# Gate and up of the 64-channel shared block in one 128-column stationary, and the turn of the combine weights one unit later

## Chip, cores and metric

One core of one Trainium2 chip. The metric is the device time of one execution in microseconds (us). Engines are named as the profile names them: PE is TensorE (PEld its weight loads), ACT ScalarE, DVE VectorE, POOL GpSimd, SP the engine that issues the DMAs.

## What is computed

A small vision transformer block for 16 images of 37 tokens (592 tokens, 192 channels): patch embedding with positions, attention with L1-normalised queries and keys, and a mixture of experts with 16 routed experts of 96 inner channels and a shared expert of 192. The change is in the last part:

```python
def _forward(x, ...):
    idx, w = _route(x, router_w, router_b, corr_bias)      # 2 of 4 groups, then 4 of 16 experts
    c = (one_hot(idx, E) * w[..., None]).sum(1)            # combine weights, one per token and expert
    h = silu(einsum('th,ehi->tei', x, gWg) + gbg) * (einsum('th,ehi->tei', x, gWu) + gbu)
    out_e = einsum('tei,eih->teh', h, gWd) + gbd
    moe_out = einsum('te,teh->th', c, out_e)
    hs = silu(x @ sWg + sbg) * (x @ sWu + sbu)             # shared expert, 192 inner channels
    return moe_out + hs @ sWd + sbd
```

## The kernel before

All inner channels stand in one row of 1728 (192 shared, then 16 x 96 routed), cut into 14 blocks m of at most 128. Block 0 has 128 shared channels, block 1 the other 64, blocks 2 to 13 have 128 routed ones each. Tokens are cut into two parts j of 256 and 336. A unit u is one block with one part; there are 28. Their order (`UNITS`) is blocks 0 to 4 with the first part (units 0 to 4), blocks 0 to 4 with the second (units 5 to 9), then block by block with both parts. So the 64-channel block is unit 1 (256 tokens) and unit 6 (336 tokens).

Weights and tokens are each split into a high and a low part in a rounded format, so that one product of 192 input channels is five matmuls (`product`): hi, lo, hi over the first 128 input channels, hi, lo over the rest. A unit has a `gate` (five matmuls into bank `u % 2` of PSUM) and an `up` (five into bank `2 + u % 2`). ScalarE makes sigmoid(gate + bias) (`sigmoid`, L703), VectorE multiplies it with gate + bias (`gated`, L1079), and the product with up + bias is made in one of two ways: by VectorE from PSUM (`times_up`, L1089), or, for the units in `BY_POOL` (6 to 12), by ScalarE copying up out of PSUM (`copy_up`, L719) and GpSimd multiplying (L926). These units are those during which VectorE also computes the routing.

The order of the work is written out by hand, one `for step in range(STEPS)` loop for each engine, with waits on semaphores. Step u does unit u. Two waits matter here: `gate(u)` waits until `gated(u - 2)` has read its bank, and `up(u)` until the copy or product of unit u - 2 has read its own.

The routing stands in the same loops. VectorE takes the scores before `gated(7)` (`take_scores`, `group_scores`, `compare_groups`, L1109 to L1129), GpSimd makes the group masks (L844 to L857), VectorE chooses the experts after `gated(9)` and makes the combine weights after `gated(10)` (L1137 to L1152). At step `ROUTE_AT - 1` TensorE turns them to rows (`turn_combine`, L535, five transposes), ScalarE copies the rows to SBUF (L779, L780), SP stores them to DRAM (L325) and loads them back broadcast over the channels of each block (L329, 24 DMAs); GpSimd then multiplies each block with its weights (`weigh`, L837). From step `ROUTE_AT` on TensorE mixes in the second matrix of each block (`down`, L562, ten matmuls for a block, two a tile), at the earliest `down(m)` at step `ROUTE_AT + m`, all accumulating in banks 4 to 6 to the end. `down` of the shared blocks needs no weights; block 1's also reads the combine rows, which carry the biases.

Of the kernel before, what the change touches and what calls it, by code (L numbers as in the profile page):

```python
# [32 lines left out]
PARTS = [(0, 2 * 128), (2 * 128, T - 2 * 128)]  # L33
# [14 lines left out]
def rows_of(m):  # L48
    return BLOCKS[m][1]
# [14 lines left out]
CHUNK = 2  # L64
# [13 lines left out]
FIRST_SPLITS = 6  # L78
# [52 lines left out]
def tower(nc, patches, patch_w_in, small, x_w, moe_w, down_w, down_b, spread, out):  # L131
# [6 lines left out]
    with ExitStack() as ctx:  # L138
        def sb(name, shape, t=f32):
            return ctx.enter_context(nc.sbuf_tensor(name, shape, t))  # L140

        def sem(name):
            return ctx.enter_context(nc.semaphore(name))
# [59 lines left out]

        sig_g = sb("sig_g", [128, S_SLOTS, PART_MAX])
        up_b = sb("up_b", [128, UP_SLOTS, PART_MAX])

        hid = sb("hid", [128, BLOCK_SLOTS, T])

# [56 lines left out]
        s_sig, s_gated, s_prod, s_hid = sem("s_sig"), sem("s_gated"), sem("s_prod"), sem("s_hid")  # L265
        s_hid_late = sem("s_hid_late")
        s_up_copied, s_prod_pool = sem("s_up_copied"), sem("s_prod_pool")
        s_block_down = sem("s_block_down")
        s_down, s_out_tok = sem("s_down"), sem("s_out_tok")
        s_stored = sem("s_stored")  # L270
# [76 lines left out]
        def _(pe):  # L347
# [149 lines left out]
            def hidden(u, at, bank, done):  # L497

                m, j = UNITS[u]
                a, n = PARTS[j]  # L500
                r = rows_of(m)
                at *= r
                hi, lo = moe_hi[:, m % MOE_SLOTS, :], moe_lo[:, m % MOE_SLOTS, :]
                product(ps[0:r, bank + u % 2, 0:n],
                        [hi[:, at:at + r], hi[:, at + r:at + 2 * r]], [lo[:, at:at + r], lo[:, at + r:at + 2 * r]],
                        lambda i: x2T[:, i, a:a + n]).then_inc(done, 1)

            def gate(u):
# [11 lines left out]
                hidden(u, 0, 0, s_gate)  # L520

            def up(u):
                if u >= 2:

                    if u - 2 in BY_POOL:
                        pe.wait_ge(s_up_copied, BY_POOL.index(u - 2) + 1)
                    else:
                        pe.wait_ge(s_prod, by_vector(u - 2))
                hidden(u, 2, 2, s_up)

            def turn_combine():
# [108 lines left out]
        def _(act):  # L640
# [27 lines left out]
            def split_moe(m):  # L668
                c = m // CHUNK
                w = 4 * rows_of(m)  # L670
                act.wait_ge(s_moe_in[c % RAW_SLOTS], 16 * (c // RAW_SLOTS + 1))
                if m >= MOE_SLOTS:

                    act.wait_ge(s_up, 1 + max(u for u in range(NU) if UNITS[u][0] == m - MOE_SLOTS))
# [22 lines left out]
            def sigmoid(u):  # L697
                m, j = UNITS[u]
                n, r = PARTS[j][1], rows_of(m)
                act.wait_ge(s_gate, u + 1)  # L700
                if u >= S_SLOTS:
                    act.wait_ge(s_gated, u - S_SLOTS + 1)
                act.activation(sig_g[0:r, u % S_SLOTS, 0:n], ps[0:r, u % 2, 0:n], ACT.Sigmoid,  # L703
                               bias=col("gate_b")[0:r, m:m + 1]).then_inc(s_sig, 1)

            def scores_of(j):
# [2 lines left out]
                act.activation(scoresT[:, a:a + n], ps[0:EXPERTS, 7 if j == 0 else 4, 0:n], ACT.Sigmoid,  # L709
                               bias=col("router_b")[0:EXPERTS, :]).then_inc(s_scoresT, 1)  # L710

            def copy_up(u):

                m, j = UNITS[u]
                n, r, i = PARTS[j][1], rows_of(m), BY_POOL.index(u)
                act.wait_ge(s_up, u + 1)
# [46 lines left out]
            high_of(7)  # L763
            sigmoid(0)
            sigmoid(1)
            take_xT(7)
            high_of(8)
            sigmoid(2)
# [21 lines left out]
        def _(pool):  # L790
# [8 lines left out]
            def low(o, x, hi, done):  # L799

                pool.tensor_tensor(o, x, hi.bitcast(f32), ALU.subtract).then_inc(done, 1)  # L801

            def split_moe(m):
                c = m // CHUNK
                w = 4 * rows_of(m)
                pool.wait_ge(s_moe_hi, m + 1)
                low(moe_lo[:, m % MOE_SLOTS, 0:w], moe_raw[:, c % RAW_SLOTS, 512 * (m % CHUNK):512 * (m % CHUNK) + w],
                    moe_hi[:, m % MOE_SLOTS, 0:w], s_moe_lo)

            def root_of(t):  # L810
                n = TILES[t % NT][1]
# [123 lines left out]
        def _(dve):  # L935
# [336 lines left out]
```

## Time and profile before

| | |
|---|---|
| timed runs | 121.15 us median of 3 (121.12 to 121.94) |
| profiled execution, its own time | 120.34 us |
| its span, first to last instruction | 118.5 us |
| granted TensorE clock, mean | 0.998 of 2.4 GHz |

Times in the rows below are microseconds from the start of the span. A line of a timeline gives start, duration, engine, line of the kernel, operation, out<-in (partitions x elements) and count; neighbouring instructions of a kind are merged, and a matmul's duration includes its passage through the array, so that the spacing of starts is what it occupies. In square brackets stands idle time of the engine just before, and what ended it. L numbers are lines of the kernel before.

### The profile page before, as it was taken

What the parts mean: (1) busy time and instruction counts of PE and PEld (TensorE: products, weight loads), DVE (VectorE), ACT (ScalarE), POOL (GpSimd) and SP (SyncE); (2) the same over time, 40 slices, a digit from 0 to 9 for tenths busy, and PEclk for the clock granted to TensorE, in tenths of its full rate; (3) what the DMA queues carried; (4) which work ended last, traced back from release to release, by engine and by line L of the source; (5) the groups of instructions that cost most, each with busy time, mean ns of one, the idle gap of its engine ahead of it and who ended that gap; (6) DMA issues with size and microseconds to landing.
All of it is one profiled execution on the core that took longest, in us unless ns stands there. A gap on an engine that the chain in (4) does not pass through costs nothing.

```text
span 118.5 us, 2266 instructions
## 1 busy us (share of the span) xinstructions
PE 110.2 (93%) x768; PEld 100.9 (85%) x768; DVE 61.7 (52%) x194; ACT 44.8 (38%) x111; POOL 64.9 (55%) x103
## 2 busy tenths in 40 slices
PE   6969976999999999999998989999999999999990
PEld 2559966989799798888987979999999999999980
DVE  0046999716801496698469493527333333333721
ACT  5000654471564415455657558315313131111100
POOL 6002786493498435543445887299994949423000
PEclk9999999999999999999999999999999999999999
DMA  3999999200007450000006000488893000000005
GB/s 100 291 373 408 415 354 337 114 1 0 0 14 195 156 177 0 6 0 0 0 0 177 6 3 13 102 269 233 269 265 96 0 0 0 6 0 0 0 0 153
DMA packets 5516, 13.43 MB, mean 113 GB/s; under 512 B 785, under 2 KB 1778, under 8 KB 5378
## 3 DMA queue, kind: packets, MB, share of 16 engines
q1 hardware_dynamic: 5506, 13.30, 34.4%
q8 instruction: 6, 0.10, 0.3%
q14 instruction: 4, 0.03, 0.1%
HBM read 12.80 MB, written 0.49 MB: 112 GB/s over the span
## 4 chain that ended last, share of the span: by engine, by line
PE 74%; DVE 8%; DMA 4%; issue 4%; ACT 3%; POOL 2%; SPq 2%; DVEq 0%; POOLq 0%
PE ps L355 35%; PE ps L562 19%; PE ps L380 7%; PE ps L461 5%; DMA patch_sb<-in_patches 4%; PE ps L443 3%; PE ps L396 2%; PE ps L477 2%; DVE h_tok L1009 1%; DVE stats L958 1%; ACT sig_g L703 1%; ACT kv_tok L690 1%; DVE marked L1141 1%; SPq L289 1%; SPq L294 1%
## 5 line engine op out<-in xcount | busy, mean ns | idle before, releaser
L355 PE MATMUL ps<-x1T,moe_hi 128*128 128x256 f32 (+3 forms) x168 | 40.8, 311 | 1.1 <-DVE wide L1079 0.8
L355 PE MATMUL ps<-x1T,moe_lo 128*128 128x256 f32 (+3 forms) x112 | 32.5, 298 | 0.0
L355 PEld LDWEIGHTS ps<-x1T,moe_hi 128*128 128x128 f32 (+1 forms) x168 | 28.2, 184 | 2.4 <-issue 1.7
L1079 DVE SCALAR_TENSOR_TENSOR wide<-ps,small_sb,sig_g 128x256 f32<-128x256 f32 (+3 forms) x28 | 14.5, 523 | 27.0 <-ACT sig_g L703 26.9
L703 ACT ACTIVATE sig_g<-ps,small_sb 128x256 f32<-128x256 f32 (+3 forms) x28 | 14.2, 506 | 30.5 <-PE ps L355 30.4
L562 PE MATMUL ps<-patch_sb,hid 128*128 128x192 f32 (+3 forms) x140 | 24.7, 326 | 0.0
L801 POOL TENSOR_TENSOR moe_lo<-moe_raw,moe_hi 128x512 fp32r<-128x512 f32 (+1 forms) x14 | 17.2, 1239 | 9.9 <-ACT moe_hi L676 9.8
L562 PEld LDWEIGHTS ps<-patch_sb,hid 128*128 128x128 f32 (+3 forms) x140 | 22.1, 182 | 0.2
L355 PEld LDWEIGHTS ps<-x1T,moe_lo 128*128 128x128 f32 (+1 forms) x112 | 20.7, 185 | 0.1
L814 POOL TENSOR_TENSOR root<-root,half_power 128x1 f32<-128x1 f32 (+1 forms) x10 | 5.5, 550 | 14.9 <-DVE root L970 14.9
L380 PEld LDWEIGHTS ps<-patch_sb 128*128 128x128 f32 (+1 forms) x60 | 10.0, 191 | 2.8 <-DMA patch_sb<-in_patch_w 1.8
L380 PE MATMUL ps<-patch_sb 128*128 128x192 f32 (+1 forms) x60 | 11.2, 341 | 1.2 <-DMA patch_sb<-in_patches 1.2
L1089 DVE SCALAR_TENSOR_TENSOR wide<-ps,small_sb,wide 128x256 f32<-128x256 f32 (+1 forms) x18 | 9.4, 521 | 1.9
L1034 DVE TENSOR_TENSOR wide<-ps,small_sb 96x384 f32<-96x384 f32 x8 | 4.3, 552 | 9.7 <-PE ps L443 9.5
L646 ACT ACTIVATE split_tok<-normed 128x192 fp32r<-128x192 f32 (+1 forms) x10 | 3.6, 362 | 15.0 <-DVE normed L978 15.0
L676 ACT ACTIVATE moe_hi<-moe_raw 128x512 fp32r<-128x512 f32 (+1 forms) x14 | 8.4, 606 | 0.0
L355 PE MATMUL ps<-x1T,xw_hi 128*96 128x304 f32 (+2 forms) x30 | 7.4, 310 | 0.8 <-ACT x1T L665 0.8
L355 PE MATMUL ps<-xw_hi,x1T 128*128 128x384 f32 x24 | 7.4, 361 | 0.0
L355 PE MATMUL ps<-x1T,xw_lo 128*96 128x304 f32 (+2 forms) x20 | 6.0, 306 | 0.0
L461 PEld LDWEIGHTS ps<-wide 96*96 96x96 f32 x64 | 5.8, 165 | 0.1
L985 DVE SCALAR_TENSOR_TENSOR small_sb<-small_sb 128x192 f32<-128x192 f32 (+1 forms) x5 | 2.0, 417 | 7.4 <-DMA small_sb<-in_small 7.4
L461 PE MATMUL ps<-wide 96*96 96x37 f32 x64 | 5.9, 251 | 0.0
(96 smaller groups left out, 153.4 us busy)
## 6 DMA issues: line engine op xcount, KB each, us to landing
moe_raw<-in_moe_w SPq DMA_DIRECT2D x7, 512.0 KB, 3.7
patch_sb<-in_down_w SPq DMA_DIRECT2D x1, 1344.0 KB, 5.8
patch_sb<-in_patches SPq DMA_DIRECT2D x3, 384.0 KB, 5.7
xw_raw<-in_x_w SPq DMA_DIRECT2D x1, 592.0 KB, 7.2
patch_sb<-in_patch_w SPq DMA_DIRECT2D x2, 288.0 KB, 3.6
patch_sb<-c_dram SPq DMA_DIRECT2D x2, 222.0 KB, 3.1
xw_hi<-c_dram SPq DMA_DIRECT2D x2, 222.0 KB, 3.9
c_own<-c_dram SPq DMA_DIRECT2D x2, 222.0 KB, 4.1
```

The source lines that it names most:

```text
L355: last = pe.matmul(o, a, b, start=(i == 0), stop=(i == len(terms) - 1))
L380: last = pe.matmul(ps[0:n, t % 2, 0:D], tile[:, k, :], patch_w[:, k, :], start=(k == 0), stop=(k == PATCH_K - 1))
L461: last = pe.matmul(ps[0:HALF_D, 6 + m, TOK * i:TOK * (i + 1)], kv_blocks[:, im, HALF_D * m:HALF_D * (m + 1)], qT[:, m, TOK * im:TOK * (im ...
L562: last = pe.matmul(gather(t), hid[0:r, m % BLOCK_SLOTS, a:a + n], down_raw[0:r, m, :], start=(m == 0 and t % 2 == 0), stop=(m == MB - 1), ...
L646: act.activation(split_tok[0:n, t % 3, 0:D], normed[0:n, t % 3, :], ACT.Copy).then_inc(s_tok_hi, 1)
L676: act.activation(moe_hi[:, m % MOE_SLOTS, 0:w], moe_raw[:, c % RAW_SLOTS, a:a + w], ACT.Copy).then_inc(s_moe_hi, 1)
L703: act.activation(sig_g[0:r, u % S_SLOTS, 0:n], ps[0:r, u % 2, 0:n], ACT.Sigmoid, bias=col("gate_b")[0:r, m:m + 1]).then_inc(s_sig, 1)
L801: pool.tensor_tensor(o, x, hi.bitcast(f32), ALU.subtract).then_inc(done, 1)
L814: pool.tensor_tensor(root[0:n, t, 1:2], root[0:n, t, 0:1], half_power[0:n, :], ALU.pow).then_inc(s_root, 1)
L1034: dve.tensor_tensor(kv_blocks[:, 2 * p:2 * p + 2, :], ps[0:HALF_D, b:b + 2, 0:D], col("blocks")[0:HALF_D, :].unsqueeze(1).broadcast_to([HA ...
L1079: dve.scalar_tensor_tensor(out=prod[0:r, u % T_SLOTS, 0:n], in0=ps[0:r, u % 2, 0:n], scalar=col("gate_b")[0:r, m:m + 1], in1=sig_g[0:r, u ...
L1089: dve.scalar_tensor_tensor(out=made(u), in0=ps[0:r, 2 + u % 2, 0:n], scalar=col("up_b")[0:r, m:m + 1], in1=prod[0:r, u % T_SLOTS, 0:n], op ...
```

## The change

Block 1's gate and up weights, 64 columns each, are laid side by side when they are split into high and low parts, so that one stationary of 128 columns gives gate in partitions 0 to 63 and up in partitions 64 to 127 of the same bank. Its two units lose their `up` on TensorE. ScalarE copies the upper half to a tile of its own in SBUF (`copy_half`), and VectorE's `times_up` takes it from there; unit 6 leaves `BY_POOL`. The gate two units later waits for the copy too. `ROUTE_AT` goes from 13 to 14: the turn of the combine weights stands behind the products of unit 13 instead of 12, the first `down` at step 14 and the second at 15 instead of 13 and 14; all later ones stay in their steps. The diff, cut to its core:

```diff
-ROUTE_AT, SPREAD_AT, LAG = 13, 15, 2
+ROUTE_AT, SPREAD_AT, LAG = 14, 15, 2
...
-BY_POOL = list(range(6, 13))
+HALF_UNITS = [u for u in range(NU) if rows_of(UNITS[u][0]) == 64]
+BY_POOL = [u for u in range(6, 13) if u not in HALF_UNITS]
...
+        up_half = sb("up_half", [64, len(HALF_UNITS), PART_MAX])
...
+                if u - 2 in HALF_UNITS:
+                    pe.wait_ge(s_half_up, HALF_UNITS.index(u - 2) + 1)
+                if u in HALF_UNITS:
+                    gate_and_up(u)
+                else:
+                    hidden(u, 0, 0, s_gate)
+
+            def gate_and_up(u):
...
+                hi, lo = moe_hi[:, m % MOE_SLOTS, :], moe_lo[:, m % MOE_SLOTS, :]
+                product(ps[:, u % 2, 0:n], [hi[:, 0:128], hi[:, 128:256]], [lo[:, 0:128], lo[:, 128:256]],
+                        lambda i: x2T[:, i, a:a + n]).then_inc(s_gate, 1)
 
             def up(u):
+                if u in HALF_UNITS:
+                    return
+                before = u - 4 if u - 2 in HALF_UNITS else u - 2
...
-                act.activation(moe_hi[:, m % MOE_SLOTS, 0:w], moe_raw[:, c % RAW_SLOTS, a:a + w], ACT.Copy).then_inc(s_moe_hi, 1)
+                act.activation(sides_first(moe_hi[:, m % MOE_SLOTS, 0:w], m, True),
+                               sides_first(moe_raw[:, c % RAW_SLOTS, a:a + w], m), ACT.Copy).then_inc(s_moe_hi, 1)
...
+            def copy_half(u):
+
+                n, i = PARTS[UNITS[u][1]][1], HALF_UNITS.index(u)
+                act.wait_ge(s_gate, u + 1)
+                act.activation(up_half[:, i, 0:n], ps[64:128, u % 2, 0:n], ACT.Copy).then_inc(s_half_up, 1)
...
-                dve.wait_ge(s_up, u + 1)
+                if u in HALF_UNITS:
+                    dve.wait_ge(s_half_up, HALF_UNITS.index(u) + 1)
+                    up_from = up_half[:, HALF_UNITS.index(u), 0:n]
+                else:
+                    dve.wait_ge(s_up, ups(u))
+                    up_from = ps[0:r, 2 + u % 2, 0:n]
                 dve.wait_ge(s_gated, u + 1)
-                dve.scalar_tensor_tensor(out=made(u), in0=ps[0:r, 2 + u % 2, 0:n],
+                dve.scalar_tensor_tensor(out=made(u), in0=up_from,
```

Three places in the engines' queues. First TensorE at unit 6, before: turn of the scores (L493), gate, up, gate of unit 7 (`ps` is PSUM, `x1T` the tokens, `moe_hi` and `moe_lo` the weights).

```order
L493 MATMUL ps<-small_sb,scoresT 80x16
L355 MATMUL ps<-x1T,moe_hi 64x336 [waits s_xT,s_gated,s_moe_lo,s_moe_hi]
L355 MATMUL ps<-x1T,moe_lo 64x336
L355 MATMUL ps<-x1T,moe_hi 64x336 x2
L355 MATMUL ps<-x1T,moe_lo 64x336
L355 MATMUL ps<-x1T,moe_hi 64x336 [waits s_prod]
L355 MATMUL ps<-x1T,moe_lo 64x336
L355 MATMUL ps<-x1T,moe_hi 64x336 x2
L355 MATMUL ps<-x1T,moe_lo 64x336
L355 MATMUL ps<-x1T,moe_hi 128x336 [waits s_xT,s_gated,s_moe_lo,s_moe_hi]
```

Now, at the same place of TensorE:

```order
L507 MATMUL ps<-small_sb,scoresT 80x16
L369 MATMUL ps<-x1T,moe_hi 128x336 [waits s_xT,s_gated,s_moe_lo,s_moe_hi]
L369 MATMUL ps<-x1T,moe_lo 128x336
L369 MATMUL ps<-x1T,moe_hi 128x336 x2
L369 MATMUL ps<-x1T,moe_lo 128x336
L369 MATMUL ps<-x1T,moe_hi 128x336 [waits s_xT,s_gated,s_moe_lo,s_moe_hi]
```

The five matmuls of up are gone, and unit 6's gate writes 128 rows. Second, VectorE from unit 6 to the routing, before:

```order
L1079 SCALAR_TENSOR_TENSOR wide<-ps,small_sb,sig_g 64x336 [waits s_sig,s_gate]
L1109 COPY scores<-ps 128x64 [waits s_scores_ps,s_zero]
L1111 COPY scores<-ps 80x16
L1113 TENSOR_TENSOR choice<-scores,small_sb 128x80 [waits s_scores]
L1119 TENSOR_TENSOR pair_sums<-choice 128x20x2 [waits s_dve]
```

Now (`wide` holds the products of gate, `hid` those of the shared blocks after up):

```order
L1124 SCALAR_TENSOR_TENSOR wide<-ps,small_sb,sig_g 64x336 [waits s_sig,s_gate]
L1139 SCALAR_TENSOR_TENSOR hid<-up_half,small_sb,wide 64x336 [waits s_gated,s_half_up]
L1159 COPY scores<-ps 128x64 [waits s_scores_ps,s_zero]
L1161 COPY scores<-ps 80x16
L1163 TENSOR_TENSOR choice<-scores,small_sb 128x80 [waits s_scores]
L1169 TENSOR_TENSOR pair_sums<-choice 128x20x2 [waits s_dve]
```

One instruction has come in ahead of the scores; on GpSimd the `L926 TENSOR_TENSOR hid<-wide,up_b 64x336` that stood ahead of the group masks is gone. Third, TensorE from up of unit 12 to the first down, before:

```order
L355 MATMUL ps<-x1T,moe_lo 128x256
L535 MATMUL ps<-small_sb,combine_cols 81x128 [waits s_combine]
L535 MATMUL ps<-small_sb,combine_cols 81x128 x3
L535 MATMUL ps<-small_sb,combine_cols 81x80
L355 MATMUL ps<-x1T,moe_hi 128x336 [waits s_xT,s_gated,s_moe_lo,s_moe_hi]
...
L355 MATMUL ps<-x1T,moe_hi 128x336 [waits s_up_copied]
...
L562 MATMUL ps<-patch_sb,hid 128x192 [waits s_down_in,s_prod,s_c_rows]
```

Now, from gate of unit 13:

```order
L369 MATMUL ps<-x1T,moe_hi 128x336 [waits s_xT,s_gated,s_moe_lo,s_moe_hi]
...
L369 MATMUL ps<-x1T,moe_hi 128x336 [waits s_up_copied]
...
L565 MATMUL ps<-small_sb,combine_cols 81x128 [waits s_combine]
L565 MATMUL ps<-small_sb,combine_cols 81x128 x3
L565 MATMUL ps<-small_sb,combine_cols 81x80
L369 MATMUL ps<-x1T,moe_hi 128x256 [waits s_gated,s_moe_lo,s_moe_hi]
...
L592 MATMUL ps<-patch_sb,hid 128x192 [waits s_down_in,s_prod,s_c_rows]
```

The turn has moved behind gate and up of unit 13 (336 tokens), and gate and up of unit 14 (256 tokens) now stand between it and the first down.

## Rows read from the trace of the kernel before

**Rows 1.** The page, busy time of each engine

```profile
PE 110.2 (93%) x768; PEld 100.9 (85%) x768; DVE 61.7 (52%) x194; ACT 44.8 (38%) x111; POOL 64.9 (55%) x103
```

**Rows 2.** The chain that ended last, pieces: start, duration, what

```profile
60.90 0.54 ACT sig_g L703
...
64.55 0.63 POOL beaten L844 x2
...
72.14 1.62 PE ps L355 x10
73.76 1.63 PE ps L562 x10
```

**Rows 3.** Timeline of PE, units 1 to 3 and the last turn of tokens

```profile
50.51 0.28 PE L355 MATMUL ps<-x1T,moe_hi 128*64 128x256 f32 x1
...
51.09 0.28 PE L355 MATMUL ps<-x1T,xw_hi 128*16 128x256 f32 x1
...
52.94 0.39 PE L355 MATMUL ps<-x1T,moe_hi 128*128 128x256 f32 x1 [0.18 <-DVE hid L1089]
...
55.62 0.40 PE L396 MATMUL ps<-small_sb,split_tok 80*128 80x80 f32 x3
```

**Rows 4.** Timeline of PE: units 6, 7, 9, 12, the turn, unit 13, downs

```profile
60.70 0.32 PE L355 MATMUL ps<-x1T,moe_hi 128*64 128x336 f32 x1
...
61.46 0.31 PE L355 MATMUL ps<-x1T,moe_hi 128*128 128x336 f32 x1
...
65.09 0.39 PE L355 MATMUL ps<-x1T,moe_hi 128*128 128x336 f32 x1 [0.41 <-DVE wide L1079]
...
69.96 0.36 PE L355 MATMUL ps<-x1T,moe_hi 128*128 128x256 f32 x1 [0.38 <-DVE wide L1079]
...
71.40 0.74 PE L535 MATMUL ps<-small_sb,combine_cols 128*81 128x128 f32 x5
71.97 0.39 PE L355 MATMUL ps<-x1T,moe_hi 128*128 128x336 f32 x1
...
73.60 1.79 PE L562 MATMUL ps<-patch_sb,hid 128*128 128x192 f32 x10
...
82.29 1.79 PE L562 MATMUL ps<-patch_sb,hid 128*128 128x192 f32 x10
```

**Rows 5.** Timeline of DVE: `times_up` of unit 1, units 5 and 6, routing, unit 11

```profile
54.18 0.47 DVE L1089 SCALAR_TENSOR_TENSOR hid<-ps,small_sb,wide 64x256 f32<-64x256 f32 x1
...
59.48 0.57 DVE L1079 SCALAR_TENSOR_TENSOR wide<-ps,small_sb,sig_g 128x336 f32<-128x336 f32 x1 [0.99 <-ACT sig_g L703]
60.16 0.57 DVE L1089 SCALAR_TENSOR_TENSOR hid<-ps,small_sb,wide 128x336 f32<-128x336 f32 x1
61.53 0.56 DVE L1079 SCALAR_TENSOR_TENSOR wide<-ps,small_sb,sig_g 64x336 f32<-64x336 f32 x1 [0.81 <-ACT sig_g L703]
62.02 0.21 DVE L1109 COPY scores<-ps 128x64 f32<-128x64 f32 x1
...
62.62 0.79 DVE L1119 TENSOR_TENSOR pair_sums<-choice 128x40 f32<-128x40 f32 x1
63.33 0.19 DVE L1120 TENSOR_TENSOR pair_sums<-choice 128x40 f32<-128x40 f32 x1
...
64.39 1.03 DVE L1079 SCALAR_TENSOR_TENSOR wide<-ps,small_sb,sig_g 128x336 f32<-128x336 f32 x2
...
71.26 0.95 DVE L1079 SCALAR_TENSOR_TENSOR wide<-ps,small_sb,sig_g 128x336 f32<-128x336 f32 x2
```

**Rows 6.** Timeline of POOL: splits, product of unit 6, first weighings

```profile
54.74 0.32 POOL L820 TENSOR_TENSOR split_tok<-normed,split_tok 80x64 fp32r<-80x64 f32 x1 [0.97 <-ACT split_tok L646]
...
59.98 1.30 POOL L801 TENSOR_TENSOR moe_lo<-moe_raw,moe_hi 128x512 fp32r<-128x512 f32 x1 [1.66 <-ACT moe_hi L676]
62.34 1.01 POOL L926 TENSOR_TENSOR hid<-wide,up_b 64x336 f32<-64x336 f32 x1 [1.06 <-ACT up_b L719]
...
78.32 3.16 POOL L837 TENSOR_TENSOR hid<-wide,patch_sb 128x256 f32<-128x256 f32 x4
```

**Rows 7.** Timeline of SP's queue, store of the combine rows

```profile
72.91 0.33 SPq L325 DMA_DIRECT2D c_dram<-hid  x1
```

**Rows 8.** Windows: stretch, its length, PE busy (x), PEclk, DMA share, GB/s

```profile
16.50:19.50 3.00, 1.31 (x10) 1.00 0.81 259
```

More of the change, by code:

```diff
@@ L82, with ups @@
 SPLIT_AT.update({2 * m - SPLIT_AHEAD: m for m in range(8, MB)})
+def ups(u):
+    return u + 1 - sum(h <= u for h in HALF_UNITS)
 def by_vector(u):
@@ L216, in tower, with sides_first @@
         ps = ctx.enter_context(nc.psum_tensor("ps", [128, 8, 512], f32))
+        def sides_first(w, m, together=False):
+            if rows_of(m) == 128:
+                return w
+            return w.rearrange("p (k g c) -> p g k c" if together else "p (g k c) -> p g k c", g=2, k=2)
         def col(name):
@@ L267, in tower @@
         s_up_copied, s_prod_pool = sem("s_up_copied"), sem("s_prod_pool")
+        s_half_up = sem("s_half_up")
         s_block_down = sem("s_block_down")
@@ L519, in gate @@
                     pe.wait_ge(s_gated, u - 1)
-                hidden(u, 0, 0, s_gate)
-            def up(u):
-                if u >= 2:
-                    if u - 2 in BY_POOL:
-                        pe.wait_ge(s_up_copied, BY_POOL.index(u - 2) + 1)
+                if u - 2 in HALF_UNITS:
[5 more added lines that the diff above has]
+            def gate_and_up(u):
+                m, j = UNITS[u]
+                a, n = PARTS[j]
+                hi, lo = moe_hi[:, m % MOE_SLOTS, :], moe_lo[:, m % MOE_SLOTS, :]
+                product(ps[:, u % 2, 0:n], [hi[:, 0:128], hi[:, 128:256]], [lo[:, 0:128], lo[:, 128:256]],
+                        lambda i: x2T[:, i, a:a + n]).then_inc(s_gate, 1)
+            def up(u):
+                if u in HALF_UNITS:
+                    return
+                before = u - 4 if u - 2 in HALF_UNITS else u - 2
+                if before >= 0:
+                    if before in BY_POOL:
+                        pe.wait_ge(s_up_copied, BY_POOL.index(before) + 1)
                     else:
-                        pe.wait_ge(s_prod, by_vector(u - 2))
+                        pe.wait_ge(s_prod, by_vector(before))
                 hidden(u, 2, 2, s_up)
@@ L672, in split_moe @@
                 if m >= MOE_SLOTS:
-                    act.wait_ge(s_up, 1 + max(u for u in range(NU) if UNITS[u][0] == m - MOE_SLOTS))
+                    last = max(u for u in range(NU) if UNITS[u][0] == m - MOE_SLOTS)
+                    if last in HALF_UNITS:
+                        act.wait_ge(s_gate, last + 1)
+                    else:
+                        act.wait_ge(s_up, ups(last))
                 a = 512 * (m % CHUNK)
-                act.activation(moe_hi[:, m % MOE_SLOTS, 0:w], moe_raw[:, c % RAW_SLOTS, a:a + w], ACT.Copy).then_inc(s_moe_hi, 1)
+                act.activation(sides_first(moe_hi[:, m % MOE_SLOTS, 0:w], m, True),
+                               sides_first(moe_raw[:, c % RAW_SLOTS, a:a + w], m), ACT.Copy).then_inc(s_moe_hi, 1)
             def copy_q(j):
@@ L715, in copy_up @@
                 n, r, i = PARTS[j][1], rows_of(m), BY_POOL.index(u)
-                act.wait_ge(s_up, u + 1)
+                act.wait_ge(s_up, ups(u))
                 if i >= UP_SLOTS:
@@ L765, in _ @@
             sigmoid(1)
+            copy_half(1)
             take_xT(7)
@@ L774, in _ @@
                     sigmoid(step)
+                    if step in HALF_UNITS:
+                        copy_half(step)
                     if step in BY_POOL:
@@ L806, in split_moe @@
                 pool.wait_ge(s_moe_hi, m + 1)
-                low(moe_lo[:, m % MOE_SLOTS, 0:w], moe_raw[:, c % RAW_SLOTS, 512 * (m % CHUNK):512 * (m % CHUNK) + w],
-                    moe_hi[:, m % MOE_SLOTS, 0:w], s_moe_lo)
+                low(sides_first(moe_lo[:, m % MOE_SLOTS, 0:w], m, True),
+                    sides_first(moe_raw[:, c % RAW_SLOTS, 512 * (m % CHUNK):512 * (m % CHUNK) + w], m),
+                    sides_first(moe_hi[:, m % MOE_SLOTS, 0:w], m, True), s_moe_lo)
             def root_of(t):
@@ L1086, in times_up @@
                 n, r = PARTS[j][1], rows_of(m)
-                dve.wait_ge(s_up, u + 1)
+                if u in HALF_UNITS:
+                    dve.wait_ge(s_half_up, HALF_UNITS.index(u) + 1)
+                    up_from = up_half[:, HALF_UNITS.index(u), 0:n]
+                else:
+                    dve.wait_ge(s_up, ups(u))
+                    up_from = ps[0:r, 2 + u % 2, 0:n]
                 dve.wait_ge(s_gated, u + 1)
-                dve.scalar_tensor_tensor(out=made(u), in0=ps[0:r, 2 + u % 2, 0:n],
+                dve.scalar_tensor_tensor(out=made(u), in0=up_from,
                                          scalar=col("up_b")[0:r, m:m + 1], in1=prod[0:r, u % T_SLOTS, 0:n],
```

## Prediction

> **What bounds the kernel now.** I read the page's busy line first. TensorE is busy for 93% of the span [rows 1], so removing products looks like removing time, and ten products go. The question is whether TensorE was the last to arrive at the places where they go. For that I read the chain that ended last, then the timelines of TensorE, VectorE and GpSimd around units 1, 6 and 13.
>
> The kernel's last part is bound by TensorE: the chain enters it at 72.14 and every later step is products to 115 us [rows 2]. Whatever is added to TensorE's queue after 72 us is paid in full. Before that it is different. From unit 6 the chain leaves TensorE: ScalarE's sigmoid of unit 6 (60.90), VectorE's scores, GpSimd's group masks (64.55), VectorE's choice of experts, and only then TensorE again [rows 2]. This routing chain runs in VectorE's queue, and the gate products of units 9, 12 and 13 stand behind it, since each waits until `gated` of two units earlier has emptied its bank. The reader should see two stalls, 0.41 us before the gate of unit 9 and 0.38 us before that of unit 12, both released by L1079 [rows 4]. TensorE is early there; VectorE sets the time.
>
> **Unit 1: five products less, no time less.** Its up products begin at 50.51 and the router's at 51.09, so 0.58 us go. But a little later up of unit 2 starts at 52.94 after a wait for VectorE (L1089, `times_up` of unit 0) and the last turn of tokens at 55.62 follows the norm chain; neither hangs on unit 1's up products [rows 3]. TensorE arrives 0.58 us earlier and waits 0.58 us longer. The new copy on ScalarE (64x256) falls in its idle time between the sigmoid of unit 1 and the turned tokens, and the gate of unit 3, which now waits for it, comes more than 2 us later. I count 0, from -0.1 to +0.1.
>
> **Unit 6: five products less, one VectorE instruction more, in the routing chain.** The up products took from 60.70 to 61.46, 0.76 us [rows 4]. The fused gate streams the same 336 columns as before, so its result is ready when it was. On VectorE, however, unit 6 was a unit whose product GpSimd made (L926); now VectorE makes it, between `gated` of unit 6 and `take_scores`. The pair L1079 and L1089 of unit 5 starts 59.48 and 60.16, 0.68 apart; an L1079 lets the next instruction in after 0.49 (61.53 to 62.02) [rows 5]. So `times_up` of unit 6 starts at 61.53 + 0.68 = 62.21 and the scores at 62.70 instead of 62.02: +0.67 at the head of the chain. Its input, the copy on ScalarE, starts when the sigmoid (60.90, 0.54 us [rows 2]) lets it in, near 61.4, and ends near 61.9, in time. If reading both tensors from SBUF is a little quicker than from PSUM, +0.57.
>
> Against this stands what GpSimd no longer does. Its L926 of unit 6 ran from 62.34 to 63.35 [rows 6]. In that stretch the first `pair_sums` (L1119, 128x40) took 0.79 us and ended at 63.41, just behind it; the next, L1120, of the same shape, took 0.19 [rows 5]. I read that as VectorE held up by GpSimd's instruction. With it gone, L1119 should cost 0.19: -0.60. Sum for the head of the chain: +0.67 - 0.60 = +0.07. The bounds are -0.05 (a quicker `times_up`, relief whole) and +0.67 (no relief). I take +0.07, since the two rows of one shape side by side are the nearest evidence.
>
> The Trainium skill ("SBUF — State Buffer", section "Who interferes with whom") says that a VectorE instruction with two SBUF inputs and a GpSimd instruction that reads SBUF exclude each other, and the later one waits for the whole of the other. By that rule the relief is whole and the sum is the one above; by a reading without such a lock it would be 0.60 more. The same rule speaks against the change in another place: both `times_up` of the 64-channel block now take two SBUF inputs, where one came from PSUM. Here it would cost nothing: GpSimd's split before unit 6 ends at 59.98 + 1.30 = 61.28, ahead of 62.21, and for unit 1 the next GpSimd instruction starts at 54.74, behind 54.18 + 0.47 [rows 5, 6].
>
> So the gate of unit 9 starts at 65.09 + 0.07 = 65.16. TensorE is ready there 0.76 us earlier than before, and the stall grows from 0.41 to about 1.25 us. The saved products become idle time. From there to `gated` of unit 10 everything hangs on the chain and shifts by 0.07.
>
> **The turn of the combine weights one unit later.** Before, the five turns started at 71.40 and the gate of unit 13 at 71.97 [rows 4]. That gate also needs `gated` of unit 11, which starts on VectorE at 71.26 [rows 5]; in this trace the gate of unit 9 starts 0.70 after its own `gated` (64.39 to 65.09), so the gate of unit 13 could not have started before 71.26 + 0.70 = 71.96. The turns stood in a hole of TensorE that was there in any case and cost nothing. Now they stand behind up of unit 13. The hole stays empty: gate of unit 13 at 71.96 + 0.07 = 72.03, and gate and up end their issue some 1.63 later, 73.66, as 71.97 to 73.60 before [rows 4]. Then the turns: 71.97 - 71.40 = 0.57, plus about 0.08 for one more change between the two kinds of product (the first gate product behind turns took 0.39 in place of 0.31). That is +0.65 on an engine that has no hole from here to the end. Bounds: +0.5 (the five turns alone at the spacing of the three at 55.62, whose span is 0.40) to +0.8.
>
> **What the later turn moves.** SP issues the store of the combine rows 1.51 us after the turns begin (72.91 [rows 7]); now at 73.66 + 1.51 = 75.17, so +2.26. The broadcasts and with them GpSimd's first weighing follow: 78.32 + 2.26 = 80.6; its first two of four end 1.6 later, 82.2. TensorE takes that block at 82.29 + 0.72 = 83.0 [rows 4, 6]. Slack 0.8 us, before it was 2.4; later blocks are no tighter, since GpSimd needs 1.6 us for a block's two weighings, or 2.9 with a split, and TensorE over 3 from one down to the next (1.62 + 1.63 [rows 2]). SP has no weight loads behind this store, only the broadcasts. The bias block's down also waits for the rows, and so does the first down: they are there at about 75.2, and TensorE comes at 73.66 + 0.65 + 1.3 = 75.6. On ScalarE the two row copies now stand between the sigmoids of units 13 and 14; the products that wait for those come over 2 us later. All of this costs 0, and would cost up to some tenths if the slack of 0.4 or 0.8 were misjudged.
>
> **Sum.** 0 + 0.07 + 0.65 = +0.72 us on the profiled execution of 120.34 us (span 118.5 and 1.8 around it): 121.06. The median of the timed runs is 121.15, 0.8 above that execution, so I forecast 121.15 + 0.72 = 121.87. The bounds of the parts give +0.35 to +1.6, 121.5 to 122.7.
>
> **Rivals.**
> 1. *Slower by more than 1%: no relief on VectorE.* L1119 was slow for a reason of its own, being the first `pair_sums`, and `times_up` of unit 6 lengthens the routing chain by its full 0.67. Everything behind is later by it: 0.67 + 0.65 = +1.32, 122.47. For it speaks that one row alone shows the long 0.79. Against it: it ends within 0.06 of GpSimd's end, and GpSimd's 64-row instruction took 1.01, long too. It decides once less than 0.1 of the 0.60 comes back.
> 2. *Faster: TensorE is the bound after all.* Its 93% and the removed 0.58 + 0.76 = 1.34 speak for it. If unit 6's part counts and the turns still fill a hole, 121.15 - 0.76 = 120.4; if both parts count, 119.8, just over 1%. Against it stand the four rows in which VectorE releases TensorE or TensorE starts when VectorE allows. For it to happen, the scores would have to start earlier than now, and no edit does that.
> 3. *The late combine weights starve TensorE.* If the first weighed block is 1.3 us later than I work out, TensorE waits 0.5 at its down: 122.4. The slack of 0.8 speaks against it.
> 4. *The change of TensorE's idle pattern lowers its clock.* A hole of 1.25 us is new. But between 16.5 and 19.5 TensorE was busy for 1.31 of 3.00 us and its granted clock stayed 1.00 (2.4 GHz) [rows 8]. If it fell to 1.2 GHz for 4 us of products, some 2 us: 123.9.
>
> **How the numbers follow.** A measurement of this kernel tells about 1% (1.2 us) from no change. Forecast 0.79; rival 1 0.10; rival 2 0.06, a third of it over 1% faster; rival 3 0.03; rival 4 0.02. The forecast's own range is 121.5 to 122.6; I widen it to 120.9 for part of rival 2 and for how far single runs lie apart (121.12 to 121.94), and to 122.7 for rival 1. Faster by over 1%: 0.03. Slower by over 1%, which needs +1.21: rivals 1 and 4 and a little of the forecast's tail, 0.14. Within 1%: 0.83.
>
> **What would show it.** In the new profile: no idle time saved around unit 1 (up of unit 2 still waits for L1139, the new line of `times_up`); the first `pair_sums` near 0.19; gate of unit 9 at about 65.2 behind a stall over 1 us; a hole of about 0.7 us before gate of unit 13 at 72.0, and the turns at about 73.7; the first down at 75.6. The prediction is wrong if the first `pair_sums` is still 0.8 us, if gate of unit 13 starts clearly before 71.9, or if a down waits for GpSimd.

## The result, and the profile after

The changed kernel took 122.94 us (median of 4 runs, 122.75 to 123.38), the kernel before 121.55 us beside it (4 runs, 121.12 to 123.16): ratio 1.0158, 95% interval 1.010 to 1.0215. The forecast was 121.87, range 120.9 to 122.7. One thing has to be known to read this number: each run also lists TensorE's mean granted clock, and over all measurements of this case it was either 0.996 to 1.00 or 0.982 to 0.986 (a few 0.972), for either kernel; a run with the lower value is some 1.4 us longer, and all four runs here of the changed kernel had it, while the profiled execution of before had 0.998.

The new profile spans 121.6 us against 118.5, its own time is 123.38. Where the 3.1 us lie, by the chain that ended last of the changed kernel (start, duration, what):

```profile
3.05 5.86 DMA patch_sb<-in_patches
...
19.87 5.50 PE ps L369 x25
...
58.02 0.40 PE ps L410 x3
...
63.31 0.54 ACT sig_g L738
...
67.04 0.62 POOL beaten L889 x2
...
74.45 1.77 PE ps L369 x10
76.22 0.51 PE ps L565 x5
76.73 1.24 PE ps L369 x10
77.96 1.62 PE ps L592 x10
```

The sigmoid of unit 6 (63.31) answers to 60.90 and the group masks (67.04) to 64.55 in [rows 2]; the last turn of tokens (58.02) to 55.62 in [rows 3]. The distance is 2.40 at the turn, so most of it arose before the change is reached. The first two lines show where: the first patches landed later, and 25 products took 5.50 us. The same two lines of the kernel before:

```profile
3.05 5.24 DMA patch_sb<-in_patches
...
19.25 4.03 PE ps L355 x25
```

The patches cost 0.62 and the products 1.47. Neither is in the change: up to here both programs issue the same instructions. Why the products were slow stands in the windows of the changed kernel (stretch, length, PE busy (x), PEclk, DMA share, GB/s):

```profile
17.00:20.00 3.00, 1.33 (x10) 1.00 0.67 194
20.00:22.00 2.00, 2.00 (x10) 0.57 1.00 425
22.00:24.00 2.00, 2.00 (x10) 0.58 0.10 42
24.00:26.00 2.00, 2.00 (x15) 1.00 0.06 15
```

In the kernel before:

```profile
16.40:19.40 3.00, 1.31 (x9) 1.00 0.83 266
19.40:21.40 2.00, 2.00 (x15) 1.00 1.01 425
21.40:23.40 2.00, 2.00 (x16) 1.00 0.10 34
```

After the same 1.3 us of work in 3 us the granted clock fell for about 3.4 us to its lower level (1.2 GHz; worked out from the shares 0.57 and 0.58 of the two 2 us windows) in one execution and stayed at 2.4 GHz in the other. The two profiled executions took 123.38 and 120.34 us, 3.04 apart, which leaves 3.04 - 0.62 - 1.47 = 0.95 us for the change. Its places, TensorE's timeline of the changed kernel:

```profile
55.03 0.39 PE L369 MATMUL ps<-x1T,moe_hi 128*128 128x256 f32 x1 [0.58 <-DVE hid L1139]
...
58.02 0.40 PE L410 MATMUL ps<-small_sb,split_tok 80*128 80x80 f32 x3 [0.38 <-POOL split_tok L867]
...
67.58 0.39 PE L369 MATMUL ps<-x1T,moe_hi 128*128 128x336 f32 x1 [1.01 <-DVE wide L1124]
...
72.44 0.36 PE L369 MATMUL ps<-x1T,moe_hi 128*128 128x256 f32 x1 [0.37 <-DVE wide L1124]
...
74.45 0.39 PE L369 MATMUL ps<-x1T,moe_hi 128*128 128x336 f32 x1 [0.57 <-DVE wide L1124]
...
76.06 0.67 PE L565 MATMUL ps<-small_sb,combine_cols 128*81 128x128 f32 x5
76.52 0.36 PE L369 MATMUL ps<-x1T,moe_hi 128*128 128x256 f32 x1
```

The hole ahead of the gate of unit 9 grew from 0.41 [rows 4] to 1.01, and a new one of 0.57 stands ahead of the gate of unit 13: both where they were forecast, and smaller than the forecast 1.25 and 0.7. New and not forecast is the wait of 0.38 ahead of the last turn of tokens (58.02).

To compare kernels without what happens ahead of the change, I measure from the first gate product (48.66 in the kernel before, 50.74 changed) to the start of VectorE's last additions (114.64 and 117.63): 65.98 and 66.89 us, so +0.91; and from the same product to the last turn of tokens: 6.96 and 7.28, so +0.32. For the changed kernel:

```profile
117.63 1.47 DVE L1237 TENSOR_TENSOR h_tok<-ps,h_tok 128x384 f32<-128x384 f32 x3 [2.05 <-PE ps L592]
```

### The profile page after: what moved, and what is told of

Same layout as the page of the kernel before. It is cut to its first block, busy times and chain, and to the rows that moved or that the text cites. A ratio compares the mean times of both kernels' runs of the same rounds, so it can differ in the third digit from the quotient of the medians.

```text
span 121.6 us, 2246 instructions
## 1 busy us (share of the span) xinstructions
PE 111.2 (91%) x758; PEld 101.4 (83%) x758; DVE 61.9 (51%) x195; ACT 45.0 (37%) x112; POOL 63.9 (53%) x102
## 4 chain that ended last, share of the span: by engine, by line
PE 70%; DVE 11%; DMA 5%; issue 4%; ACT 3%; POOL 3%; SPq 2%; DVEq 0%; POOLq 0%
PE ps L369 33%; PE ps L592 18%; PE ps L394 7%; DMA patch_sb<-in_patches 5%; PE ps L475 4%; PE ps L457 2%; PE ps L491 2%; PE ps L410 2%; DVE wide L1124 2%; DVE h_tok L1054 1%; DVE stats L1003 1%; ACT sig_g L738 1%; ACT kv_tok L725 1%; SPq L303 1%; DVE marked L1191 1%
## 5 line engine op out<-in xcount | busy, mean ns | idle before, releaser
L369 PE MATMUL ps<-x1T,moe_hi 128*128 128x256 f32 (+1 forms) x162 | 39.7, 313 | 2.7 <-DVE wide L1124 2.0
L369 PE MATMUL ps<-x1T,moe_lo 128*128 128x256 f32 (+1 forms) x108 | 31.5, 298 | 0.0
L369 PEld LDWEIGHTS ps<-x1T,moe_hi 128*128 128x128 f32 x162 | 27.7, 188 | 4.3 <-issue 3.3
L369 PEld LDWEIGHTS ps<-x1T,moe_lo 128*128 128x128 f32 x108 | 20.4, 189 | 0.0
L394 PE MATMUL ps<-patch_sb 128*128 128x192 f32 (+1 forms) x60 | 11.7, 351 | 1.4 <-DMA patch_sb<-in_patches 1.4
L369 PE MATMUL ps<-x1T,xw_hi 128*96 128x304 f32 (+2 forms) x30 | 8.6, 352 | 0.8 <-ACT x1T L695 0.8
L369 PE MATMUL ps<-x1T,xw_lo 128*96 128x304 f32 (+2 forms) x20 | 6.8, 344 | 0.0
L882 POOL TENSOR_TENSOR hid<-wide,patch_sb 128x256 f32<-128x256 f32 (+1 forms) x6 | 4.8, 828 | 3.0 <-DMA patch_sb<-c_dram 3.0
L369 PEld LDWEIGHTS ps<-x1T,xw_hi 128*96 128x96 f32 (+1 forms) x30 | 5.2, 180 | 1.3 <-ACT x1T L695 1.1
L910 POOL TENSOR_TENSOR wide<-wide,scale_qk 96x296 f32<-96x296 f32 x4 | 2.6, 679 | 6.9 <-DVE scale_qk L1072 6.9
```

The costliest lines, as they stand in the source:

```text
L369: last = pe.matmul(o, a, b, start=(i == 0), stop=(i == len(terms) - 1))
L394: last = pe.matmul(ps[0:n, t % 2, 0:D], tile[:, k, :], patch_w[:, k, :], start=(k == 0), stop=(k == PATCH_K - 1))
L882: pool.tensor_tensor(hid[:, m % BLOCK_SLOTS, a:a + n], prod[:, u % T_SLOTS, 0:n], c_wide(m - SHARED_MB)[:, a:a + n], ALU.mult).then_inc(s_ ...
```

## The experiments

Twelve measurements. "Turn" and "end" are the two intervals just named, from each kernel's profile; "time" is the median of the timed runs with a mean granted clock of 0.996 or more (in brackets their number and that of all). "Ratio" is that to before on the same chip with its 95% interval, taken over the runs within 1.5% of the fastest of their kernel; these can have either clock, so it is blunt here: for r1 to r5, r8, r9 and r12 the interval contains 1. The profiles' intervals carry the argument.

| kernel | turn | end | time | ratio |
|---|---|---|---|---|
| before | 6.96 | 65.98 | 120.61 (35 of 77) | |
| changed | 7.28 | 66.89 | none of 4 | 1.0158 (1.010 to 1.0215) |
| r1 changed again | 7.29 | 66.93 | 121.32 (6 of 6) | 1.0022 (0.9965 to 1.0079) |
| r2 fused only | 7.28 | 66.38 | 120.98 (5 of 6) | 1.0006 (0.9938 to 1.0075) |
| r3 turn only | 6.97 | 66.51 | 121.27 (3 of 6) | 1.0043 (0.9972 to 1.0114) |
| r4 changed, warmed | 7.28 | 66.95 | 121.22 (5 of 6) | 1.0020 (0.9958 to 1.0083) |
| r5 unit 1 apart | 6.95 | 66.03 | 120.62 (3 of 10) | 1.0029 (0.9956 to 1.0101) |
| r6 filler | 7.04 | 66.70 | 121.19 (4 of 10) | 1.0101 (1.004 to 1.0161) |
| r7 GpSimd back | 7.27 | 66.96 | 121.50 (6 of 10) | 1.0077 (1.0016 to 1.0139) |
| r8 late `times_up` | 7.27 | 65.86 | 120.46 (4 of 10) | 1.0010 (0.9950 to 1.0069) |
| r9 late, swapped | 6.99 | 65.57 | 120.38 (6 of 10) | 0.9967 (0.9923 to 1.001) |
| r10 reordered | 6.98 | 65.08 | 119.94 (7 of 12) | 0.9944 (0.9894 to 0.9993) |
| r11 reordered, warmed | 6.99 | 65.05 | 119.89 (10 of 12) | 0.9941 (0.9905 to 0.9978) |
| r12 before, warmed | 6.96 | 66.07 | 120.57 (10 of 12) | 0.9980 (0.994 to 1.002) |

**r1, the changed kernel again.**

> The changed kernel once more, beside the kernel before on the same chip. Its profile lay 3.0 us above that of before: 0.6 from a later first patch transfer, 1.5 from a stretch at 20 to 23 us in which the granted clock was 1.2 GHz, 0.3 from a VectorE instruction held up at 55.3, 0.1 from the routing chain, 0.5 from the turn. Theory A: the low clock at 20 us comes by chance to either kernel and is no part of the change; then before shows it in some runs here too, and the two medians lie 0.9 to 1.0 us apart among runs of like clock (ratio 1.007 to 1.009). Theory B: it belongs to the change: all runs of this one have a mean clock near 0.985, all of before 0.998, ratio 1.016 or more.

All six runs had a mean clock of 0.997 or more, 121.32 us; of before's eleven beside it four had, 120.47, and seven had less. Theory A holds: the low clock comes to either kernel. That all four runs of the first measurement had it, and none of these six, is chance as far as the record shows; it is why the ratio was 1.0158 there and is 1.0022 here. The changed kernel is 0.85 us slower than before at this clock, ratio 1.007. At the low clock (0.982 to 0.986) it is the same: 122.94 in the first measurement against 122.02 of before (40 runs), +0.9.

**r2 and r3, the two parts alone.** In the diff against the changed kernel, r2 is:

```diff
-ROUTE_AT, SPREAD_AT, LAG = 14, 15, 2
+ROUTE_AT, SPREAD_AT, LAG = 13, 15, 2
```

r3 is the kernel before with the opposite edit.

> The fused stationary alone, the turn of the combine weights back behind unit 12. Theory of the sum: +0.31 (VectorE held at the last norm) and +0.08 (routing chain), nothing for the turn: +0.4 us against before at like clock, the gate of unit 13 right behind the turns. Rival (TensorE is the bound and the ten products count): 1.3 us faster than before.

> The kernel before with the turn alone one unit later. Theory of the sum: a hole of 0.5 to 0.7 us before the gate of unit 13 where the turns stood, since that gate waits for gated of unit 11, and the turns paid behind up of unit 13: +0.5 to +0.65 us at like clock. Rival (the turn made TensorE wait for the combine weights and moving it frees it): 0 or faster.

The end came at 66.38 and 66.51, +0.40 and +0.53; together 0.93, which is what both make (0.91 and 0.95). So the parts do not interact. Ten products less did not by themselves make the kernel faster. In r3 the hole is there without any fusion, and TensorE's timeline shows the turns behind it:

```profile
72.43 0.40 PE L355 MATMUL ps<-x1T,moe_hi 128*128 128x336 f32 x1 [0.58 <-DVE wide L1079]
...
74.05 0.67 PE L535 MATMUL ps<-small_sb,combine_cols 128*81 128x128 f32 x5
74.52 0.36 PE L355 MATMUL ps<-x1T,moe_hi 128*128 128x256 f32 x1
```

From the start of the turns to the next gate it is 0.47 here and 0.46 in the changed kernel, less than the 0.57 of [rows 4].

**r5, r6 and r9, why unit 1 costs 0.32.** In the changed kernel VectorE's first instruction of the last norm took 0.52 us:

```profile
55.29 0.52 DVE L1006 SCALAR_TENSOR_TENSOR root<-root 80x1 f32<-80x1 f32 x1
```

and on GpSimd the split of tile 8 stood beside it:

```profile
55.06 0.32 POOL L865 TENSOR_TENSOR split_tok<-normed,split_tok 128x64 fp32r<-128x64 f32 x1 [0.44 <-ACT split_tok L676]
55.34 0.46 POOL L867 TENSOR_TENSOR split_tok<-normed,split_tok 128x128 fp32r<-128x128 f32 x1
```

In the kernel before the two engines' lines were

```profile
53.19 0.20 DVE L961 SCALAR_TENSOR_TENSOR root<-root 80x1 f32<-80x1 f32 x1
```

```profile
53.03 0.32 POOL L820 TENSOR_TENSOR split_tok<-normed,split_tok 128x64 fp32r<-128x64 f32 x1 [0.50 <-ACT split_tok L646]
53.31 0.46 POOL L822 TENSOR_TENSOR split_tok<-normed,split_tok 128x128 fp32r<-128x128 f32 x1
```

VectorE's instruction has 80 elements. Where it starts 0.12 us ahead of GpSimd's it takes 0.20; where it starts 0.05 ahead, it ends at 55.81, just behind GpSimd's end at 55.80. The 0.52 came again in r1 and r2, with leads of 0.05 and 0.04. The Trainium skill ("SBUF — State Buffer", section "Who interferes with whom") has it that a VectorE instruction with two SBUF inputs and a GpSimd instruction reading SBUF exclude each other and the loser waits for the whole of the other; the row of the 0.52 agrees, for an instruction with both inputs in SBUF and one element a partition. The recorded starts do not tell which engine loses: VectorE's is the earlier one here, and GpSimd's first, shorter split overlaps the VectorE instruction in both kernels, in the kernel before without costing anything. Three kernels test whether this is the 0.32. r5, with the turn of the combine weights at its old place, gives unit 1 its two products again:

```diff
-HALF_UNITS = [u for u in range(NU) if rows_of(UNITS[u][0]) == 64]
+HALF_UNITS = [6]
...
-            copy_half(1)
```

> The fused kernel with the turn at its old place, and unit 1 (256 tokens) with its gate and up in two products again; only unit 6 stays fused. Theory (the 0.32 us of unit 1 come from its missing products: TensorE turns the next tokens earlier, ScalarE's high part of tile 8 starts 0.07 earlier, GpSimd's second split instruction then starts before VectorE's first instruction of the last norm and holds it to 0.52 us instead of 0.20): that VectorE instruction is back at 0.20, and from the gate of unit 0 to the last turn of tokens it takes 6.97 us as in the kernel before, not 7.28. From that gate to the end 66.0 to 66.1 against 66.38. Rival (the 0.3 us come from the new copy on ScalarE or from unit 6's side): 7.28 stays in part.

r6 keeps the fusion and fills the place of the products with idle ones:

```diff
                 if step == 2:
+                    keep_warm(3, 7)
                     router(0)
```

> The changed kernel with three idle products of 512 columns (0.65 us of TensorE) where unit 1's up products were, ahead of the router. Theory: as for the kernel with unit 1 apart; work added to TensorE makes it 0.3 us faster, VectorE's instruction at 0.20, gate of unit 0 to last turn 6.97 and to the end 66.6 against 66.93. Rival (TensorE is the bound there, or the ScalarE copy is the cause): 0 to 0.65 us slower.

VectorE's instruction took 0.21 and 0.23 us, the turn came after 6.95 and 7.04, the end after 66.03 and 66.70 (r5 against r2's 66.38, r6 against 66.93). In r6 more work on TensorE made this stretch 0.23 us shorter. The lines of r6, VectorE's and GpSimd's:

```profile
54.36 0.23 DVE L1007 SCALAR_TENSOR_TENSOR root<-root 80x1 f32<-80x1 f32 x1
```

```profile
54.54 0.45 POOL L868 TENSOR_TENSOR split_tok<-normed,split_tok 128x128 fp32r<-128x128 f32 x1
```

The timed runs do not resolve this: six of r6's ten had the low clock, and the other four have a median of 121.19 against 121.32 in r1. r9 has the same products on TensorE as r2 and only changes ScalarE's order, so that its next high part starts later, together with the edit of r8 below:

```diff
-            copy_half(1)
             take_xT(7)
+            copy_half(1)
```

> The fused kernel with the turn at its old place, times_up of unit 6 late as before, and on ScalarE the copy of unit 1's upper half behind the turned tokens of tile 7 instead of ahead of them, so that the high part of tile 8 starts no earlier than in the kernel before. Theory (the collision is set by that start alone, 0.07 us decide): VectorE's first instruction of the last norm takes 0.20 us, the last turn comes 6.97 us after the gate of unit 0, and to the end it takes 65.86 - 0.32 = 65.55 us, 0.4 less than the kernel before. Rival (the ScalarE copy or the earlier products matter in another way): 7.28 and 65.86 stay.

The instruction took 0.20, the turn 6.99, the end 65.57 against r8's 65.86. The high part started 3.96 us after the first gate product, where it is 3.88 in the changed kernel and 3.94 in the kernel before. The rival that blames the copy as such falls with r6, where the copy stands at its place and the 0.52 is gone, and with r9, where it is only moved.

**r7, GpSimd's work put back.** The turn is at its old place, and the product goes into a tile that nobody reads:

```diff
             for step in range(STEPS):
+                if step == 6:
+                    pool.wait_ge(s_prod, by_vector(6))
+                    pool.tensor_tensor(spare[0:64, 0:336], prod[0:64, 6, 0:336], up_half[:, 1, 0:336], ALU.mult)
```

> The fused kernel with the turn at its old place, and a multiplication of 64x336 on GpSimd into a tile that nobody reads, after times_up of unit 6, so that GpSimd reads SBUF again while VectorE makes the first pair_sums. Theory (relief): the first pair_sums takes 0.6 to 0.8 us again instead of 0.20, and everything from the gate of unit 9 on is 0.5 to 0.6 later: from the gate of unit 0 to the end 66.9 to 67.0 against 66.38. Rival (the first pair_sums was long for another reason): 0.20 and 66.4 stay.

End 66.96, as the theory of relief had it, but by another instruction than I named. VectorE's timeline of r7:

```profile
64.66 0.83 DVE L1168 TENSOR_TENSOR choice<-scores,small_sb 128x80 f32<-128x80 f32 x1
65.53 0.20 DVE L1174 TENSOR_TENSOR pair_sums<-choice 128x40 f32<-128x40 f32 x1
```

GpSimd's product ran from 64.49 to 65.39, and it held the addition ahead of the first `pair_sums`, 0.83 where r2 has 0.24; `pair_sums` itself stayed at 0.20. The same addition in r2, and GpSimd's timeline of r7:

```profile
63.55 0.24 DVE L1163 TENSOR_TENSOR choice<-scores,small_sb 128x80 f32<-128x80 f32 x1
```

```profile
64.49 0.90 POOL L965 TENSOR_TENSOR spare<-wide,up_half 64x336 f32<-64x336 f32 x1 [1.63 <-DVE hid L1144]
```

So in both cases the two-input instruction that meets it pays about 0.6 (0.79 against 0.19, 0.83 against 0.24). That the 0.79 of [rows 5] was such a wait is thereby shown for the stretch, not for the one instruction.

**r8, `times_up` of unit 6 taken out of the routing chain.** Against r2:

```diff
-                if 1 <= step < NU and step not in BY_POOL:
+                if 1 <= step < NU and step not in BY_POOL and step != 6:
                     times_up(step)
+                if step == 8:
+                    times_up(6)
```

> The fused kernel with the turn at its old place, and times_up of unit 6 on VectorE after gated of unit 8 instead of ahead of the scores. Theory (VectorE's routing chain sets the time from unit 6 to unit 13): the scores start 0.67 us earlier, the gates of units 9, 12 and 13 as well, and from the gate of unit 0 to the end it takes 65.7 us against 66.38, 0.3 less than the kernel before (65.98). Rival (TensorE or ScalarE becomes the bound at once): 66.1 or more.

End 65.86 against 66.38, 0.52 less. The gate of unit 9 starts 0.67 earlier than in r2, the gate of unit 12 only 0.53. The 0.14 between them is lost on GpSimd: one instruction of the group masks took 0.40 where r2 has 0.26, while VectorE's late `times_up` ran beside it. The lines are r2's, then r8's of GpSimd and of VectorE:

```profile
66.31 0.26 POOL L894 TENSOR_TENSOR beaten<-beaten 128x40 f32<-128x40 f32 x1
```

```profile
65.48 0.40 POOL L894 TENSOR_TENSOR beaten<-beaten 128x40 f32<-128x40 f32 x1
```

```profile
65.14 0.62 DVE L1139 SCALAR_TENSOR_TENSOR hid<-up_half,small_sb,wide 64x336 f32<-64x336 f32 x1
```

The routing chain, over VectorE and GpSimd, is what sets the time here.

**r10 and r11, the order on VectorE.** The edit to the changed kernel, turn one unit later, besides the swap of r9 (r11 adds the products of r4 below):

```diff
                 if step == SCORES_AT:
                     take_scores()
+                    gated(7)
                     group_scores()
                     compare_groups()
-                if 2 <= step < NU:
-                    gated(step)
-                if step == CHOOSE_AT:
+                elif step == CHOOSE_AT:
+                    gated(9)
+                    times_up(6)
+                    gated(10)
                     expert_choice()
-                if step == SUMS_AT:
+                elif step == SUMS_AT:
+                    gated(11)
                     chosen_sums()
-                if step == WEIGHTS_AT:
                     combine_weights()
+                elif 2 <= step < NU and step != 11:
+                    gated(step)
-                if 1 <= step < NU and step not in BY_POOL:
+                if 1 <= step < NU and step not in BY_POOL and step != 6:
```

> The fused kernel with the turn one unit later, the same swap on ScalarE, and another order on VectorE: gated of unit 7 right behind the scores, gated of units 9 and 10 and times_up of unit 6 ahead of the choice of experts, gated of unit 11 ahead of the sums. Theory (the holes ahead of the gates of units 9, 12 and 13, 1.0, 0.4 and 0.6 us, exist only because these gates wait behind the routing on VectorE): the first two holes go, one of at most 0.9 stays before the gate of unit 13, the turns start where TensorE arrives, and from the gate of unit 0 to the end it takes 64.5 to 65.3 us against 65.98 before and 66.93 changed. In the time, at like clock, 0.7 to 1.4 us less than before. Rival (the late combine weights now starve the downs, or VectorE's chain only moves its wait): 65.6 or more.

End 65.08, 0.90 less than before and 1.85 less than the changed kernel. Of TensorE's holes from unit 6 to 13 (1.01, 0.37 and 0.57 in the changed kernel) two small ones are left, ahead of up of unit 12 and of the gate of unit 13, here in r11:

```profile
69.36 0.39 PE L369 MATMUL ps<-x1T,moe_hi 128*128 128x256 f32 x1 [0.18 <-ACT up_b L762]
...
70.59 0.39 PE L369 MATMUL ps<-x1T,moe_hi 128*128 128x336 f32 x1 [0.36 <-DVE wide L1126]
```

By the profiles this version is shorter than both kernels, and against before the timed runs agree: ratio 0.9944, interval 0.9894 to 0.9993, and at like clock 119.94 against 120.61, a gain of about 0.6%. How much of it the saved products bring is not shown, since no run gives the kernel before the new order. An estimate from [rows 4]: its holes in this stretch are 0.41 and 0.38, so the order alone could bring it up to 0.79 us, and at least 0.11 of the 0.90 would be the fusion's.

> The same with three warming products in each of the two holes of TensorE at 17 to 19 us. If these holes cause the low clock (runs with a mean granted clock of 0.982 to 0.986, about half of the runs of the kernel before), none or one of ten runs shows it; if they do not, four to six do. At high clock the time is that of the same kernel without them, within 0.2 us.

**r4 and r12, the clock.** r4, r11 and r12 have this edit in the changed, the reordered and the kernel before:

```diff
             turn(1)
+            keep_warm(3, 7)
             turn(2)
+            keep_warm(3, 7)
             qk(0)
```

> The changed kernel with three warming products (bf16, 512 columns, some 0.65 us) in each of the two holes of TensorE at 17.7 and 19.1 us, ahead of the third turn of tokens and of the first q and k products. If the low clock at 20 to 23 us follows from those two holes (0.84 and 0.83 us idle), the mean clock rises from 0.986 to about 0.998 in every run and the time falls by about 1.5 us against the changed kernel without them. If the holes have nothing to do with it, the clock stays at 0.986 in most runs and the time with it, or is up to 0.2 us longer.

> The kernel before with the same six warming products. As above: no or one low run of ten if the holes are the cause, about half if not; at high clock 120.5 to 120.8 as without them.

By itself r4 tells nothing, since r1 without the products had no run of low clock either. Taken together: with them 5 of 30 runs had a mean clock below 0.99 (1 of 6, 2 of 12, 2 of 12), in the kernel before without them 42 of 77, in r10 without them 5 of 12. The same kernel on the same chip, before, had 20 of 35 without them and 2 of 12 with them (r12). TensorE was busy for 2.62 of 3 us there in r12, against 1.31. So the two holes take part in it, and they are not all of it. A timed run has only its mean clock on record, not the place where it fell. Of the five profiled executions with a low mean clock, four (changed, r6, r7, r10) lost it between 19 and 24 us; r5's shows a second place, 45 to 49 us, inside the attention's many short products, where nothing was tried (PE busy (x), PEclk, DMA share, GB/s):

```profile
44.00:46.00 2.00, 2.00 (x21) 0.80 0.09 35
46.00:48.00 2.00, 2.00 (x7) 0.50 0.00 0
48.00:50.00 2.00, 2.00 (x14) 0.85 0.00 0
```

## Why the prediction was right and wrong

- **The time, 122.94 against 121.87, outside the range: wrong.** The step that failed is the use of one profiled execution and three times as what every run does. Rows 8 were read as proof that the holes at 17 to 19 us leave the clock alone; in 42 of 77 later runs of the same kernel the mean clock was low. Rival 4 priced a fall of the clock at 2 us and gave it 0.02, and looked for it at the new hole near 66 us, where it never came. It is 1.47 us in the profile, and belongs to both kernels. The base of the sum, 121.15, is the median of three runs, between the kernel's two levels of 120.61 and 122.02. Of the miss of 1.07 us, 0.87 is the way from that base to the low level (122.02), and 0.20 is the change itself (0.92 at the low clock for the forecast 0.72).
- **The change itself, +0.72 us: measured +0.91 to +0.95 in the profiles, and +0.7 to +0.9 at like clock.** The sign holds and the size nearly, but partly by luck: the term for unit 1 is 0.32 too small and the one for the turn 0.12 too large.
- **Unit 1, 0 us within 0.1: wrong, it is +0.32.** That TensorE would only wait longer was right (the wait ahead of up of unit 2 grew from 0.18 to 0.58). What I left out is that its earlier arrival lets ScalarE begin the next high part 0.06 earlier, which cuts VectorE's lead over GpSimd from 0.12 to 0.05, and that VectorE then waits for GpSimd. I asked for such meetings among the instructions that the change adds, not among old ones that the change shifts.
- **Unit 6, +0.07 at the head of the chain: right within 0.05.** r5, where unit 6 alone is fused, ends 0.05 behind the kernel before, and r2 leaves 0.40 - 0.32 = 0.08 for it. `times_up` came in with 0.66 (63.95 to 64.61) where 0.68 was forecast, the scores 0.66 later, and the first `pair_sums` took 0.20. From `gated` of unit 6 to the second `pair_sums` the chain grew by 0.06. Another 0.06 came ahead of it: the sigmoid now starts 1.07 after its gate, before 1.01 (from the starts 62.24 and 63.31, and 59.89 and 60.90). The forecast had the gate ready when it was; 0.05 of this lies in its first product, from which the next starts 0.25 later (62.24, 62.49) instead of 0.20 (59.89, 60.09).

```profile
63.95 0.56 DVE L1124 SCALAR_TENSOR_TENSOR wide<-ps,small_sb,sig_g 64x336 f32<-64x336 f32 x1 [0.87 <-ACT sig_g L738]
64.61 0.56 DVE L1139 SCALAR_TENSOR_TENSOR hid<-up_half,small_sb,wide 64x336 f32<-64x336 f32 x1
65.10 0.21 DVE L1159 COPY scores<-ps 128x64 f32<-128x64 f32 x1
...
65.70 0.20 DVE L1169 TENSOR_TENSOR pair_sums<-choice 128x40 f32<-128x40 f32 x1
65.81 0.20 DVE L1170 TENSOR_TENSOR pair_sums<-choice 128x40 f32<-128x40 f32 x1
```

- **The turn, +0.65: right in kind, too large.** +0.53 alone (r3). The hole before the gate of unit 13 stayed empty as worked out. The mis-sized term is the five turns: they occupy 0.46, not 0.57, when no wait stands behind them; I take the other 0.11 of before as wait for the gate of unit 13.
- **The late combine weights, 0 us: right.** GpSimd waited 2.96 us for the broadcasts and began to weigh at 82.80; no down waited.

```profile
82.80 3.19 POOL L882 TENSOR_TENSOR hid<-wide,patch_sb 128x256 f32<-128x256 f32 x4 [2.96 <-DMA patch_sb<-c_dram]
```

- **Rivals 1, 2 and 3** fell: the relief came whole, TensorE is not the bound from unit 1 to unit 13, and the late combine weights held up no down.

## What to carry to other kernels

Work taken from an engine that is 93% busy gave nothing where its next instruction waits for another engine's queue. With that queue reordered the same change ended 0.90 us ahead of the kernel before (r10); how the gain divides between the order and the saved work needs a run of the order alone, which is missing here. A step that costs nothing may be standing in a hole: look what the instruction behind it waits for before moving it. And ask of each edit which old instructions of VectorE and GpSimd it shifts against each other, since 0.07 us of lead cost 0.32 here.

## What was not expected of the hardware

- A VectorE instruction of 80 elements took 0.52 us instead of 0.20 when it started 0.05 us ahead of a GpSimd instruction of 0.46 us, and 0.20 to 0.23 with a lead of 0.12 to 0.18 (before, r5, r6, r9).
- It goes the other way too: a GpSimd instruction of 128x40 took 0.40 us instead of 0.26 while VectorE's `times_up` with two SBUF inputs ran beside it (r8).
- With the same instructions and the same 1.3 us of TensorE work in 3 us, the granted clock either stayed at 2.4 GHz or fell to 1.2 for about 3.4 us, for 1.47 us of time. With six idle products in the holes the share of runs with a low mean clock was 5 in 30 over three kernels, against 42 in 77 of the kernel before. What decides in the rest stays open.
